# Non-local block on one core: last image's probabilities split in pairs of tiles, second pass in joined buffers

## What was changed

For the last image the probabilities are split in pairs of tiles (128x1024) by ScalarE (block 0: VectorE) and VectorE alone; GpSimd has no part in it. The pairs go through three places: two in the ring and one in `phi_hi`/`phi_lo`, whose content is no longer read. The waits of the second pass's first loads follow VectorE's counter. In the second pass, round 0 stays as it was. From round 1 on a piece's buffer is one row of `scores`, 1024 floats in a run, where it was two rows with 512 floats each; so each DMA has rows of 4096 bytes on the side of the core as in DRAM. Round 1 is taken out of the loop, and its loads of pieces n and n+1 (n even) both wait until the round-0 stores of both have landed, since a joined buffer lies over two of the old ones.

```diff
@@ -131,6 +131,17 @@
         y2 += [spare[3 * e] for e in range(NEXTRA)]
         x2 += [spare[3 * e + 1:3 * e + 3] for e in range(NEXTRA)]
         assert len(spare) == (CH + 1) * NEXTRA
+
+
+        def whole(n, part):
+            j = (CH + 1) * (n % 2) + part
+            return scores[:, j, (n // 2) * QT:(n // 2 + 1) * QT].rearrange("p (h n) -> p h n", h=2)
+
+        def y2_at(t, n):
+            return y2[n] if isinstance(t, int) and t == 0 else whole(n, 0)
+
+        def x2_at(t, n, c):
+            return x2[n][c] if isinstance(t, int) and t == 0 else whole(n, 1 + c)
         f_ps = ps("f_ps", [P, 4, NB])
@@ -225,15 +236,38 @@
             if not isinstance(value, int) or value > 0:
                 eng.wait_ge(s, value)
+        LAST_LO = (B - 1) * (K * NDVE)
+
         def wait_p_lo(eng, v, k, j):
-            if j in POOL_J:
+            if last_image(v):
+                eng.wait_ge(p_lo_dve, LAST_LO + (k * J + 2 * (j // 2) + 2))
+            elif j in POOL_J:
                 wait(eng, p_lo_pool, blk(v, k) * NPOOL + (POOL_J.index(j) + 1))
             else:
                 wait(eng, p_lo_dve, blk(v, k) * NDVE + (j - sum(q < j for q in POOL_J) + 1))
         def slot(j):
             return j % 4
+
+        def end_pair(k, j):
+
+            p = (k * J + j) // 2 % 3
+            if p == 2:
+                return tuple(t[:, :].rearrange("p (h n) -> p h n", h=2) for t in (phi_hi, phi_lo))
+            return ring_hi[:, 2 * p:2 * p + 2, :], ring_lo[:, 2 * p:2 * p + 2, :]
+
+        def wait_end_pair_free(eng, k, j):
+
+            eng.wait_ge(f_mm, tile(B, 0, 0))
+            eng.wait_ge(y_mm, tile(B - 1, k, j) - min(4, k * J + j))
+
+        def probs(v, k, j):
+
+            if last_image(v):
+                hi, lo = end_pair(k, j)
+                return hi[:, j % 2, :], lo[:, j % 2, :]
+            return ring_hi[:, slot(j), :], ring_lo[:, slot(j), :]
@@ -295,6 +329,9 @@
         def exp_tile(k, j):
             return scores[:, j, k * NB:(k + 1) * NB]
+
+        def exp_pair(k, j):
+            return scores[:, j:j + 2, k * NB:(k + 1) * NB]
         def first_image(b):
             return isinstance(b, int) and b == 0
@@ -381,9 +418,9 @@
                 b, cols = in_dram(t, n)
                 if part == 0:
-                    sp.dma_start(y2[n], y_dram[b, :, cols].rearrange("p (h n) -> p h n", h=2)).then_inc(y2_in[n], 16)
+                    sp.dma_start(y2_at(t, n), y_dram[b, :, cols].rearrange("p (h n) -> p h n", h=2)).then_inc(y2_in[n], 16)
                 else:
-                    sp.dma_start(x2[n][part - 1],
+                    sp.dma_start(x2_at(t, n, part - 1),
                                  x_v[b, :, part - 1, cols].rearrange("p (h n) -> p h n", h=2)).then_inc(x2_in[n], 16)
             def load_spare(i):
@@ -397,13 +434,19 @@
                 load_spare(i)
             for n in range(NBUF):
-                sp.wait_ge(p_lo_pool, (blk(B - 1, n) + 1) * NPOOL)
-                sp.wait_ge(p_lo_dve, (blk(B - 1, n) + 1) * NDVE)
+                sp.wait_ge(p_lo_dve, LAST_LO + (n + 1) * J)
                 for part in range(CH + 1):
                     load2(0, n, part)
                 load_spare(len(spare) - K + n)
             sp.wait_ge(y_out, 16 * (B * K))
-            with sp.Fori(1, ROUNDS) as t:
+            for _, n in round_of(1):
+
+                if n % 2 == 0:
+                    sp.wait_ge(out_done[n], 16 * CH)
+                    sp.wait_ge(out_done[n + 1], 16 * CH)
+                for part in range(CH + 1):
+                    load2(1, n, part)
+            with sp.Fori(2, ROUNDS) as t:
                 for _, n in round_of(t):
                     sp.wait_ge(out_done[n], t * (16 * CH))
                     for part in range(CH + 1):
@@ -505,8 +548,7 @@
                     if k == 0 and not (isinstance(v, int) and v == B - 1):
                         wait(pe, gT_copied, blk(v + 2, 0))
                 wait_p_lo(pe, v, k, j)
-                s = slot(j)
-                split_product(y_bank(v, k), [(gn_hi[:, j, :], gn_lo[:, j, :], ring_hi[:, s, :], ring_lo[:, s, :])],
+                split_product(y_bank(v, k), [(gn_hi[:, j, :], gn_lo[:, j, :], *probs(v, k, j))],
                               j == 0, j == J - 1).then_inc(y_mm, 1)
             def transpose_y(v, k):
@@ -642,16 +684,17 @@
                     wait(act, exp_done, v * (2 * J) + (J if k == 0 else 2 * J))
                 if k == 0 and j < 4:
-                    if not (isinstance(v, int) and v == B - 1):
-                        if slot(j) < 2:
-                            wait(act, g_mm, blk(v + 1, K - 1))
-                        else:
-                            wait(act, theta_mm, blk(v + 1, 2))
+                    if slot(j) < 2:
+                        wait(act, g_mm, blk(v + 1, K - 1))
                     else:
-                        wait(act, y_mm, tile(v, 0, j) - 3)
+                        wait(act, theta_mm, blk(v + 1, 2))
                 else:
                     wait(act, y_mm, tile(v, k, j) - 3)
                 nc.scalar.activation(ring_hi[:, slot(j), :], exp_tile(k, j), ACT.Identity).then_inc(p_hi_made, 1)
+
+            def end_exp_hi(k, j):
+                wait_end_pair_free(act, k, j)
+                nc.scalar.activation(end_pair(k, j)[0], exp_pair(k, j), ACT.Identity).then_inc(p_hi_made, 2)
             def theta_x_hi(b, k, c):
@@ -749,7 +792,10 @@
                             k2, j2 = (k, j + 2) if j + 2 < J else (k + 1, j + 2 - J)
                             if b is not None and j == J - 1 and k < K - 1:
                                 theta_hi(b, k + 1)
-                            if k2 < K and (k2 > 0 or (j2 >= 4 and not last_image(v))):
+                            if last_image(v):
+                                if j % 2 == 0 and 0 < k2 < K:
+                                    end_exp_hi(k2, j2)
+                            elif k2 < K and (k2 > 0 or j2 >= 4):
                                 exp_hi(v, k2, j2)
                             if k == HK - 1 and j:
                                 scaled_g_hi(v, 1, j - 1)
@@ -806,7 +852,7 @@
                 act.wait_ge(y2_in[n], t * 16 + 16)
                 wait(act, wy2_mm, before(t, n) * CH - CH)
                 s = 2 * turn(t, n)
-                nc.scalar.activation(ring_hi[:, s:s + 2, :], y2[n], ACT.Identity).then_inc(y2_hi_made, 1)
+                nc.scalar.activation(ring_hi[:, s:s + 2, :], y2_at(t, n), ACT.Identity).then_inc(y2_hi_made, 1)
             def scale_shift(t, n):
@@ -823,7 +869,7 @@
                 b, cols = in_dram(t, n)
                 for c in range(CH):
                     act.dma_start(out_v[b, :, c, cols].rearrange("p (h n) -> p h n", h=2),
-                                  x2[n][c]).then_inc(out_done[n], 16)
+                                  x2_at(t, n, c)).then_inc(out_done[n], 16)
             def second(former, pieces, following):
@@ -842,7 +888,8 @@
             act.wait_ge(var_made, 1)
             nc.scalar.activation(bn_tmp[:, 1, :], bn_tmp[:, 0, :], ACT.Sqrt).then_inc(sqrt_done, 1)
             second(None, FIRST, (1, 0))
-            with act.Fori(1, ROUNDS) as t:
+            second((0, NBUF - 1), round_of(1), (2, 0))
+            with act.Fori(2, ROUNDS) as t:
                 second((t - 1, NBUF - 1), round_of(t), (t + 1, 0))
             second((ROUNDS - 1, NBUF - 1), LAST, None)
             store(*LAST[-1])
@@ -926,6 +973,11 @@
                 wait(dve, p_hi_made, tile(v, k, j) + 1)
                 nc.vector.tensor_tensor(ring_lo[:, slot(j), :], exp_tile(k, j), f32(ring_hi[:, slot(j), :]),
                                         ALU.subtract).then_inc(p_lo_dve, 1)
+
+            def end_exp_lo(k, j):
+                dve.wait_ge(p_hi_made, tile(B - 1, k, j) + 2)
+                hi, lo = end_pair(k, j)
+                nc.vector.tensor_tensor(lo, exp_pair(k, j), f32(hi), ALU.subtract).then_inc(p_lo_dve, 2)
             def half_max(b, h):
                 wait(dve, f_stored, tile(b, (h + 1) * HK, 0))
@@ -1029,7 +1081,10 @@
                     for j in range(J):
                         if v is not None:
                             k2, j2 = (k, j + 1) if j + 1 < J else (k + 1, 0)
-                            if k2 == k and not (k == 0 and last_image(v)):
+                            if last_image(v):
+                                if j2 % 2 == 0 and 0 < k2 < K:
+                                    end_exp_lo(k2, j2)
+                            elif k2 == k:
                                 exp_lo(v, k2, j2)
                         if v is None and k < K - 1 and j == (6 if k else 0):
                             theta_lo(b, k + 1)
@@ -1043,7 +1098,7 @@
                         if v is not None and j == J - 1:
                             if b is not None and 0 < k < K - 1:
                                 theta_lo(b, k + 1)
-                            if k < K - 1:
+                            if k < K - 1 and not last_image(v):
```

(15 more changed lines are left out.)

## The computation

```python
# x: (16, 256, 64, 64) f32; IC = 128
g_x     = maxpool2(conv1x1(x, g_w, g_b))          # (b, 1024, 128)
theta_x = conv1x1(x, theta_w, theta_b)            # (b, 4096, 128)
phi_x   = maxpool2(conv1x1(x, phi_w, phi_b))      # (b, 128, 1024)
f = einsum('bni,bis->bns', theta_x, phi_x)
p = softmax(f, axis=1)                            # over the 4096 positions n
y = einsum('bns,bsi->bni', p, g_x)                # y: (b, 128, 64, 64)
wy = conv1x1(y, W_w, W_b)                         # (b, 256, 64, 64)
mean, var = of wy over batch and positions, for each channel
out = (wy - mean) * rsqrt(var + 1e-5) * bn_gamma + bn_beta + x
```

## The kernel as it stood

| what | value |
|---|---|
| measured time, median of 3 runs | 2621.51 us (2621.34 to 2622.05) |
| profiled execution: its own time, its span | 2625.36 us, 2623.2 us |
| busy: PE, VectorE (DVE), ScalarE (ACT), GpSimd (POOL) | 2386.1, 2132.6, 1782.6, 1273.4 us |
| mean DMA rate over the span | 122 GB/s |
| DMA rate in the last seven of 40 slices of the span | 266, 299, 405, 400, 399, 401, 371 GB/s |
| last image: start of ScalarE's first and last copy of y | 2166.4 and 2223.4 us |
| all packets; those under 8 KB; those under 2 KB | 167444; 167264; 12384 |

### Its profile

The page is one execution under the profiler, slowest core; times in us unless marked ns, Lnnn a source line. Parts: engine busy times, 40 slices in busy tenths (PEclk is TensorE's granted clock), DMA queues, the critical chain, the costliest instruction groups (busy, mean ns, idle before and its releaser), DMA issues. The chain is left out here.

```text
span 2623.2 us, 40553 instructions
## 1 busy us (share of the span) xinstructions
PE 2386.1 (91%) x10378; PEld 1889.0 (72%) x10378; DVE 2132.6 (81%) x4165; ACT 1782.6 (68%) x2833; POOL 1273.4 (49%) x932
## 2 busy tenths in 40 slices
PE   8999999999999999999999999999999978666655
PEld 6777777878787878787878787878787765544443
DVE  7888888888888888888888888888888876755555
ACT  1767686868585867676767676776768686655554
POOL 4456555656555555555556565656555546000000
PEclk9999999999999999999999999999999989987787
DMA  3213131212122221212121212121313128899999
GB/s 119 93 45 101 45 102 41 92 53 80 55 75 69 68 74 53 84 60 85 60 76 49 93 52 89 52 93 44 101 44 101 41 68 266 299 405 400 399 401 371
DMA packets 167444, 321.13 MB, mean 122 GB/s; under 512 B 11744, under 2 KB 12384, under 8 KB 167264
## 3 DMA queue, kind: packets, MB, share of 16 engines
q1 hardware_dynamic: 114272, 218.79, 24.9%
q10 hardware_dynamic: 52992, 100.68, 10.1%
HBM read 218.76 MB, written 100.66 MB: 122 GB/s over the span
## 5 line engine op out<-in xcount | busy, mean ns | idle before, releaser
L1188 POOL TENSOR_TENSOR ring_lo<-scores,ring_hi 128x512 fp32r<-128x512 f32 x512 | 722.0, 1411 | 514.4 <-ACT ring_hi L654 496.8
L654 ACT ACTIVATE ring_hi<-scores 128x512 fp32r<-128x512 f32 x1016 | 611.4, 623 | 273.0 <-PE ty_ps L429 256.1
L920 DVE TENSOR_SCALAR_CACHE_REDUCE scores<-f_ps 128x512 f32<-128x512 f32 x1024 | 682.5, 683 | 114.2 <-POOL ring_lo L1188 85.7
L927 DVE TENSOR_TENSOR ring_lo<-scores,ring_hi 128x512 fp32r<-128x512 f32 x512 | 535.8, 1047 | 97.5 <-ACT ring_hi L654 94.6
L636 ACT ACTIVATE scores<-scores,neg_max 128x2048 f32<-128x2048 f32 x256 | 511.1, 1997 | 12.4 <-ACT y L685 8.7
L427 PE MATMUL ty_ps<-ring_hi,gn_lo 128*128 128x512 f32 x1024 | 419.6, 410 | 23.9 <-DVE gn_lo L971 13.6
L427 PE MATMUL f_ps<-th_hi,phi_lo 128*128 128x512 f32 x992 | 403.6, 407 | 27.1 <-DVE scores L920 24.1
L428 PE MATMUL ty_ps<-ring_lo,gn_hi 128*128 128x512 f32 x1024 | 403.5, 394 | 0.0
L429 PE MATMUL ty_ps<-ring_hi,gn_hi 128*128 128x512 f32 x1024 | 403.3, 394 | 0.0
L1176 POOL TENSOR_TENSOR xm_lo<-x_raw,xm_hi 128x512 fp32r<-128x512 f32 x192 | 253.4, 1320 | 299.8 <-ACT xm_hi L664 299.8
L429 PE MATMUL f_ps<-th_hi,phi_hi 128*128 128x512 f32 x992 | 389.8, 393 | 0.0
(11 more groups left out here) (141 smaller groups left out, 3984.7 us busy)
## 6 DMA issues: line engine op xcount, KB each, us to landing
x_raw<-x_dram SPq DMA_DIRECT2D x194, 512.0 KB, 3.6
scores<-x_dram SPq DMA_DIRECT2D x126, 512.0 KB, 15.3
out_dram<-scores ACTq DMA_DIRECT2D x126, 512.0 KB, 8.5
y_dram<-y ACTq DMA_DIRECT2D x128, 256.0 KB, 2.0
scores<-y_dram SPq DMA_DIRECT2D x62, 512.0 KB, 15.8
x_raw<-x_dram SPq DMA_DIRECT2D x64, 256.0 KB, 3.1
out_dram<-x_raw ACTq DMA_DIRECT2D x2, 512.0 KB, 8.3
x_raw<-y_dram SPq DMA_DIRECT2D x1, 512.0 KB, 4.3
```

The costliest lines, as they stand in the source:

```text
L654: nc.scalar.activation(ring_hi[:, slot(j), :], exp_tile(k, j), ACT.Identity).then_inc(p_hi_made, 1)
L920: nc.vector.tensor_scalar(exp_tile(k, j), f_ps[:, j % 4, :], 1.0, None, ALU.mult, ALU.max, accum_out=block_max[:, j, k:k + 1]).then_inc(f_ ...
L927: nc.vector.tensor_tensor(ring_lo[:, slot(j), :], exp_tile(k, j), f32(ring_hi[:, slot(j), :]), ALU.subtract).then_inc(p_lo_dve, 1)
L1188: nc.gpsimd.tensor_tensor(ring_lo[:, slot(j), :], exp_tile(k, j), f32(ring_hi[:, slot(j), :]), ALU.subtract).then_inc(p_lo_pool, 1)
```

## Measured

Change in run time: -0.30%.

The changed kernel takes 2613.85 us (median of 7 runs, 2611.45 to 2615.13) and the kernel before 2621.81 us (median of 7 runs, 2618.55 to 2622.44). The ratio is 0.9970 with a 95% interval from 0.9958 to 0.9982, so 8.0 us are saved. The profiled executions took 2613.59 and 2625.36 us; that of before lies 3.6 us above its median, so their difference of 11.8 us overstates the gain.

The account below looks back on a forecast made before the run. The prediction took the DMA engines to bound the second pass from about 2250 us to the end. Its terms summed as 2621.5 - 8 - 4 + 4 = 2613.5 us; rarer dips made 2612 us likeliest, range 2603 to 2622.

Parts of the forecast that it names:

- The second pass is DMA-bound, and longer runs help: Second pass, from about 2250 us to the end: halving the packets saves 8 us, allowed range 0 to 14 us.
- The fixed cost of a packet: Second pass: if 2 to 3 of 82 ns per 2048 bytes are fixed for each packet, halving packets saves 1 to 2%.
- The attention gets shorter: Last image's attention: pairs on VectorE replace GpSimd's tiles, taking 4 us off in all, block 0 included.
- The stores of y limit a block: Last image's attention: the next copy waits for a y store, so a block can't fall much under 7.5 us.
- The joint waits of round 1: Second pass, round 1: piece 0's reload waits for piece 1's store; partly idle DMA engines lose 4 us.
- Rarer dips of the rate: Second pass: dips should be rarer with half the packets, so the likeliest time is 2612 us, below the sum of 2613.5.
- The strongest way to the other side: A 4096-byte run costs exactly two 2048-byte ones, y stores keep blocks at 8.1 us, joint waits remain, perhaps twice: 2627 us.

## Afterwards

### Why the prediction was right, and where its terms were a little off

The forecast was 2612 us with 2603 to 2622, faster at 0.70; the median is 2613.85 us against 2621.81 before. The main cause of the 8.0 us is that in the second pass, which the DMA engines bound (busy share 1.05 before, 1.02 after), runs of 4096 bytes in place of 2048 raised the rate from 401 to 411 GB/s, worth 6 to 8 us. A shorter attention adds 4.2 us to it, and the joint waits of round 1 take 3.6 us away.

- **The second pass is DMA-bound, and longer runs help (forecast -8 us, within 0 to -14).** This was right. With the changed kernel altered only so that each run of the later rounds has 2048 bytes again, it took 2621.92 us, 8.1 us more, and moved 403 GB/s. A second pair of kernels gives the same sign: with the attention of before, the second pass in joined buffers took 2619.58 us, and the joint waits alone, with 2048-byte runs, 2625.55, a difference of 6.0 us. By the rates, 136.3 MB take 339.9 us at 401 GB/s and 331.6 at 411, 8.3 us less; but other executions with 2048-byte runs had 403 and 405 GB/s, and from 405 it is only 4.9 us. So the term is 6 to 8 us.
- **The fixed cost of a packet was put at 2 to 3 ns of 82.** This step was too low. At the ceilings of 408 and 421 GB/s (the highest slices of the rate), a sixteenth of the rate gives 80.3 ns for 2048 bytes and 155.7 ns for 4096, so a long packet saves 4.9 ns against two short ones. That is 3.1% of the time at the ceiling; the dips to 374 to 384 GB/s remained, and the mean rose by 1.5 to 2.5%. The premise of 2 to 3 ns gave 1 to 2%, 3 to 7 us; the 8 us came near to what was measured because the estimate was put above its own premise, which is luck in part. The Trainium skill, page "DMA: Bandwidth & Descriptors", section "Why small descriptors are slow (HBM only)", has a fixed overhead of about 3 cycles for each packet and 32 bytes of metadata for each descriptor; with the 32 bytes a cycle at 850 MHz of its section "Where 436 GB/s comes from", an estimate is 64 + 3 + 1 = 68 cycles or 80.0 ns, and 128 + 3 + 1 = 132 cycles or 155.3 ns. The traces' 80.3 and 155.7 ns agree. The section calls packing consecutive descriptors into one packet worth it only at 256 bytes or less; the change here is another one, half as many descriptors of twice the length, and from 2048 bytes it still raised the ceiling from 408 to 421 GB/s.
- **The attention gets shorter (forecast -4 us).** Right. With the attention in pairs without GpSimd, and the second pass of before, the kernel took 2617.78 us against 2621.94, 4.2 us less. In the traces the stretch from the last image's first exponential to its last copy of y went from 83.3 to 77.8 us, 2.7 us of it before the first copy of y and 2.9 us between first and last. No kernel parts the pairs from the absence of GpSimd, so which of the two gives this is not shown.
- **The stores of y limit a block (forecast: not much under 7.5 us).** The eight copies span 57.0 us before and 54.1 after, 8.1 and 7.7 us a block. Two copies still waited for a store that took 6.96 and 7.66 us to land (7.34 and 7.63 before); those two blocks together took 16.4 us against 16.7. The other five took 37.8 against 40.3. Single blocks ran from 6.8 to 8.5 us, so the 7.5 us bound only those that waited for a store. That the stores held the two blocks is read from the chain; no kernel with a second buffer for y was tried.
- **The joint waits of round 1 (forecast +4 us).** Right. Put into the kernel before by themselves they cost 3.6 us (2625.55 against 2621.94, ratio 1.0014, interval 1.0005 to 1.0023). The DMA engines were short of work for 4.3 us more between 2240 and 2260 us, and the pass, bound by them to its end, didn't give that back. The changed kernel with its runs cut to 2048 bytes, against the kernel that has only the new attention, shows the same cost: 2621.92 against 2617.78 us, 4.1 us.
- **Rarer dips of the rate (1.5 us taken off the sum).** This step failed. The mean lay 0.7 to 1.7% under the ceiling with 2048-byte runs (401 to 405 of 408 GB/s) and 2.4% under it with 4096-byte runs (411 of 421), so the dips cost more and not less. The sum of the three terms was 2613.5 us, the measured time 2613.85; taking off more for dips moved the forecast away from it.
- **The strongest way to the other side, 2627 us,** needed a long run to cost exactly two short ones, and a block held at 8.1 us. Neither held.

How far the terms add up: new attention and joint waits make -4.2 + 3.6 = -0.6 us, and the kernel that has both with 2048-byte runs took 2621.92 us against 2621.94, no change. With the 8.1 us of the runs the sum is -8.7 us; as these 8.1 us are counted from the changed kernel itself, that sum is no further test. The new attention alone (-4.2) and the new second pass alone (-2.4) make -6.6 us against the 8.0 measured. The gaps of 0.6 to 1.4 us are within the intervals.

### What to carry to other kernels

In a stage that the DMA engines bound, take the time of one packet from the ceiling of the rate, and look at the runs even when they are already 2048 bytes long; here 4096 bytes gave 6 to 8 us of some 340. Ask beside it what the new layout makes wait: a reload that waits for two stores in place of one cost 3.6 us in a pass without slack, about half of what the longer runs gave. A small gain ahead of such a stage can reach the end: here 4.2 of 5.5 us did, with the first store of the second pass, which frees the first buffer, issued 6.1 us earlier.

### What was unexpected

With longer runs a load of the second pass takes longer from issue to landing although the rate is higher. From 2330 to 2600 us, the changed kernel:

```profile
out_dram<-scores ACTq DMA_DIRECT2D x84, 512.0 KB, 7.6
scores<-x_dram SPq DMA_DIRECT2D x78, 512.0 KB, 22.6
scores<-y_dram SPq DMA_DIRECT2D x39, 512.0 KB, 23.4
```

The kernel before, the same stretch:

```profile
scores<-x_dram SPq DMA_DIRECT2D x82, 512.0 KB, 15.8
out_dram<-scores ACTq DMA_DIRECT2D x82, 512.0 KB, 8.7
scores<-y_dram SPq DMA_DIRECT2D x41, 512.0 KB, 16.3
```

The landing of a load of x goes from 15.8 to 22.6 us; with joined buffers alone it is 23.2 and with the runs cut to 2048 bytes again 16.0, so it follows the run. Loads issued in the stretch, times landing, over 270 us, make 7.2 loads under way before (123 x 15.8 / 270) and 9.8 after (117 x 22.6 / 270): more loads are out at once, and each waits longer among them. A time to landing is therefore no measure of how fast the engines move data. Why more loads get out was not tried.

In the attention of the last image the DMA engines are busy but slow: from 2180 to 2200 us the changed kernel shows a share of 0.90 at 291 GB/s, and the second pass 1.02 at 411. What makes the packets slow there stays open.
